# K and O change layout between partition blocks through a scratch in HBM instead of SBUF-to-SBUF transfers

## The edit

Each core gets two scratch tensors in HBM. K: SyncE stores each chunk as soon as it is projected (128 rows of 2 KB), waits until all four stores have landed, and loads four blocks of 32 partitions x 8 KB, read in pieces of 512 bytes. O: four stores, one for each block of partitions, written in pieces of 512 bytes; when they have landed and `oc` is free, four loads of 128 rows of 2 KB, or for the last batch two loads of half the tokens, each after its own two stores. GpSimd issues no transfers any more. Whoever waited for a source to be free now waits for the stores, and whoever waited for data waits for the loads.

```diff
--- before.py
+++ after.py
@@ -81,8 +81,6 @@
 
 
 
-K_REGROUPS = {0: 1, 3: 2, 7: 3}
-OUT_REGROUPS = {5: (0, 0, 4), 9: (1, 0, 4), 13: (2, 0, 3), 14: (2, 3, 5)}
 ADD_AT = {10: [FIRST_O, FIRST_O + 1], 11: [FIRST_O + 2], 12: [FIRST_O + 3], 15: [FIRST_O + 4, FIRST_O + 5]}
 BIAS_AT = {2: (2, 0), 4: (2, 1), 6: (2, 2), 8: (2, 3), 10: (3, 0), 11: (3, 1), 12: (3, 2), 15: (3, 3)}
 
@@ -106,6 +104,8 @@
     x_v = x.rearrange("b (c p) n -> b c p n", p=P)
     out_v = out.rearrange("b (c p) n -> b c p n", p=P)
     wk_v = k_w_t.rearrange("(c p) o -> c p o", p=P)
+    k_scratch = nc.dram_tensor("k_scratch", (B, C, P, N), F32, kind="Internal").ap()
+    o_scratch = nc.dram_tensor("o_scratch", (B, C, P, N), F32, kind="Internal").ap()
 
     with ExitStack() as ctx:
         def sb(name, shape, dtype=F32):
@@ -168,8 +168,8 @@
         kt_landed = sems("kt_landed", B)
         oc_landed = sems("oc_landed", B + 1)
 
-        kt_pool = sems("kt_pool", B)
-        oc_pool = sems("oc_pool", B + 1)
+        k_stored = sems("k_stored", B)
+        o_stored = sems("o_stored", B + 1)
 
         def bank_pair(name):
             return ctx.enter_context(nc.psum_tensor(name, [P, 2, 512], F32))
@@ -180,24 +180,23 @@
         ps_a = bank_pair("ps_a")
 
 
-        REGROUP = [(hh, g) for g in range(G) for hh in range(HC)]
-
-        def share(numbers):
-
-            return [hg for n, hg in enumerate(REGROUP) if n in numbers]
-
-        FOURTH = (3, 7, 11, 15)
-        KT_POOL = [share((2, 5, 7, 10, 13, 15)), share(FOURTH), share(FOURTH), share(FOURTH)]
-        OC_POOL = [share(FOURTH), share(FOURTH), share((2, 5, 8, 11, 14)), share((3, 6, 9, 11, 13, 15))]
-        KT_SP, OC_SP = ([[hg for hg in REGROUP if hg not in taken] for taken in shares] for shares in (KT_POOL, OC_POOL))
-
-        def kt_dma(eng, b, hh, g):
-            return eng.dma_start(kt_in[32 * g:32 * g + 32, b % 2, hh:H:HC, :],
-                                 k_of[b][32 * hh:32 * hh + 32, :, P * g:P * g + P])
-
-        def oc_dma(eng, b, hh, g):
-            return eng.dma_start(oc[32 * hh:32 * hh + 32, :, P * g:P * g + P],
-                                 ot[32 * g:32 * g + 32, b % 2, hh:H:HC, :])
+        def k_store(eng, b, c):
+            return eng.dma_start(k_scratch[b, c], k_of[b][:, c, :])
+
+        def kt_load(eng, b, g):
+            src = k_scratch[b].rearrange("c (h d) n -> d (c h) n", d=D)
+            return eng.dma_start(kt_in[32 * g:32 * g + 32, b % 2, :, :], src[:, :, P * g:P * g + P])
+
+        def o_store(eng, b, g):
+            dst = o_scratch[b].rearrange("c (h d) n -> d (c h) n", d=D)
+            return eng.dma_start(dst[:, :, P * g:P * g + P], ot[32 * g:32 * g + 32, b % 2, :, :])
+
+        def oc_load(eng, b, c):
+            return eng.dma_start(oc[:, c, :], o_scratch[b, c])
+
+        def oc_load_half(eng, b, half):
+            tokens = slice(HALF * half, HALF * half + HALF)
+            return eng.dma_start(oc[:, :, tokens], o_scratch[b].rearrange("c p n -> p c n")[:, :, tokens])
 
         def half_of(g):
             return g * P // HALF
@@ -221,23 +220,31 @@
 
             def regroup_k(b):
 
-                sp.wait_ge(s["proj_out"], C * b + C)
+                for c in range(C):
+                    sp.wait_ge(s["proj_out"], C * b + c + 1)
+                    k_store(sp, b, c).then_inc(k_stored[b], DMA)
+                sp.wait_ge(k_stored[b], C * DMA)
                 if b >= 2:
                     sp.wait_ge(s["kt_ready"], Q * (b - 2) + Q)
-                for hh, g in KT_SP[b]:
-                    kt_dma(sp, b, hh, g).then_inc(kt_landed[b], DMA)
+                for g in range(G):
+                    kt_load(sp, b, g).then_inc(kt_landed[b], DMA)
 
             def regroup_out(b):
 
                 sp.wait_ge(s["ot_ready"], Q * b + Q)
-                if b == 0:
-                    sp.wait_ge(kt_landed[1], len(KT_SP[1]) * DMA)
-                    sp.wait_ge(kt_pool[1], len(KT_POOL[1]) * DMA)
+                for g in range(G):
+                    half = half_of(g) if b == B - 1 else 0
+                    o_store(sp, b, g).then_inc(o_stored[b + half], DMA)
+                if b > 0:
+                    sp.wait_ge(s["split_lo"], C * (B + b))
+                if b < B - 1:
+                    sp.wait_ge(o_stored[b], G * DMA)
+                    for c in range(C):
+                        oc_load(sp, b, c).then_inc(oc_landed[b], DMA)
                 else:
-                    sp.wait_ge(s["split_lo"], C * (B + b))
-                for hh, g in OC_SP[b]:
-                    half = half_of(g) if b == B - 1 else 0
-                    oc_dma(sp, b, hh, g).then_inc(oc_landed[b + half], DMA)
+                    for half in range(2):
+                        sp.wait_ge(o_stored[b + half], G // 2 * DMA)
+                        oc_load_half(sp, b, half).then_inc(oc_landed[b + half], DMA)
 
 
             STORES = [range(0), range(FIRST_O, FIRST_O + C), range(FIRST_O + C, AFTER), range(AFTER, len(ITEMS))]
@@ -423,16 +430,14 @@
             def split_out(b, i):
                 if i == 0:
                     slot_free("o", b)
-                    act.wait_ge(oc_landed[b], len(OC_SP[b]) * DMA)
-                    act.wait_ge(oc_pool[b], len(OC_POOL[b]) * DMA)
+                    act.wait_ge(oc_landed[b], C * DMA)
                 split_high("o", b, i)
 
             def split_last_out(half):
                 b = B - 1
                 if half == 0:
                     slot_free("o", b)
-                act.wait_ge(oc_landed[b + half], len([1 for _, g in OC_SP[b] if half_of(g) == half]) * DMA)
-                act.wait_ge(oc_pool[b + half], len([1 for _, g in OC_POOL[b] if half_of(g) == half]) * DMA)
+                act.wait_ge(oc_landed[b + half], DMA)
                 for i in range(C):
                     split_high("o", b, i, HALF * half, HALF * half + HALF)
 
@@ -446,14 +451,12 @@
                         act.wait_ge(s["wo_lo"], C)
                         act.wait_ge(s["wo_squared"], C)
                     if c == 0 and b == 3:
-                        act.wait_ge(kt_landed[0], len(KT_SP[0]) * DMA)
-                        act.wait_ge(kt_pool[0], len(KT_POOL[0]) * DMA)
+                        act.wait_ge(k_stored[0], C * DMA)
                     dst = k_of[b][:, c, :]
                 else:
                     n = p - FIRST_O
                     if n == 0:
-                        act.wait_ge(kt_landed[B - 1], len(KT_SP[B - 1]) * DMA)
-                        act.wait_ge(kt_pool[B - 1], len(KT_POOL[B - 1]) * DMA)
+                        act.wait_ge(k_stored[B - 1], C * DMA)
                     if n >= 4:
                         act.wait_ge(s["out_ready"], n - 3)
                     dst = yo[:, n % 4, 0:t1 - t0]
@@ -502,11 +505,9 @@
                 b, k = divmod(q, Q)
                 act.wait_ge(s["av_ps"], q + 1)
                 if k == 0 and b == 1:
-                    act.wait_ge(kt_landed[2], len(KT_SP[2]) * DMA)
-                    act.wait_ge(kt_pool[2], len(KT_POOL[2]) * DMA)
+                    act.wait_ge(k_stored[2], C * DMA)
                 if k == 0 and b >= 2:
-                    act.wait_ge(oc_landed[b - 2], len(OC_SP[b - 2]) * DMA)
-                    act.wait_ge(oc_pool[b - 2], len(OC_POOL[b - 2]) * DMA)
+                    act.wait_ge(o_stored[b - 2], G * DMA)
                 nc.scalar.activation(ot[:, b % 2, :, QT * k:QT * k + QT],
                                      ps_a[:, q % 2, :].rearrange("p (t h) -> p h t", h=H),
                                      ACT.Copy).then_inc(s["ot_ready"], 1)
@@ -625,8 +626,7 @@
 
                 b, k = divmod(q, Q)
                 if k == 0:
-                    dve.wait_ge(kt_landed[b], len(KT_SP[b]) * DMA)
-                    dve.wait_ge(kt_pool[b], len(KT_POOL[b]) * DMA)
+                    dve.wait_ge(kt_landed[b], G * DMA)
                 if q >= Q:
                     dve.wait_ge(s["v_ps"], q - Q + 1)
                 nc.vector.tensor_copy(kt[:, QT * k:QT * k + QT, :],
@@ -797,26 +797,6 @@
                                         inv[:, r, :].unsqueeze(2).to_broadcast([P, 32, H]),
                                         ALU.mult).then_inc(s["prob_ready"], 1)
 
-            def regroup_k(b):
-
-                pool.wait_ge(s["proj_out"], C * b + C)
-                if b >= 2:
-                    pool.wait_ge(s["kt_ready"], Q * (b - 2) + Q)
-                for hh, g in KT_POOL[b]:
-                    kt_dma(pool, b, hh, g).then_inc(kt_pool[b], DMA)
-
-            def regroup_out(b, first, end):
-
-                if first == 0:
-                    pool.wait_ge(s["ot_ready"], Q * b + Q)
-                    if b == 0:
-                        pool.wait_ge(kt_landed[1], len(KT_SP[1]) * DMA)
-                        pool.wait_ge(kt_pool[1], len(KT_POOL[1]) * DMA)
-                    else:
-                        pool.wait_ge(s["split_lo"], C * (B + b))
-                for hh, g in OC_POOL[b][first:end]:
```

(13 more changed lines are left out.)

## The computation

```python
def modulated_linear(x, s, aff_w, aff_b, w, b):
    style = s @ aff_w.T + aff_b
    w_mod = w[None, :, :] * style[:, None, :]
    demod = jax.lax.rsqrt(jnp.sum(w_mod * w_mod, axis=2) + EPS)
    w_mod = w_mod * demod[:, :, None]
    return jnp.einsum('bni,boi->bno', x, w_mod) + b
...
kx = modulated_linear(x, s, k_aff_w, k_aff_b, k_w, k_b)      # B, N, F = 32, 512, 512
kx = kx.reshape(B, N, H, D)                                  # H, D = 16, 32
q = k = v = kx
scores = jnp.einsum('bnhd,bnjd->bnhj', q, k) / math.sqrt(D)  # heads against heads, at each token
A = jax.nn.softmax(scores, axis=-1)
out = jnp.einsum('bnhj,bnjd->bnhd', A, v).reshape(B, N, F)
out = modulated_linear(out, s, o_aff_w, o_aff_b, o_w, o_b)
return x + out
```

## Baseline

| | before |
|---|---|
| time, median of 3 runs | 178.86 us (178.66 to 182.19) |
| span of the profiled execution, slowest core | 178.0 us |
| spans of the 8 cores | 174.1 to 178.0 us |
| busy: PE, PEld, DVE | 149.7, 116.0, 134.7 us |
| busy: ACT, POOL | 112.2, 77.4 us |
| chain of waits: DVE, PE, issue, DMA | 44%, 36%, 10%, 5% |
| DMA | 20.30 MB in 21139 packets, 65 GB/s of HBM traffic over the span |

### Profiler output for the unedited kernel

One profiled execution on the slowest core, in us unless ns is written; L12 is line 12 of the kernel. 1 busy time (PEld: TensorE's weight loads), 2 busy tenths in 40 slices (PEclk: granted clock), 3 DMA queues, 4 the chain that ended last, 5 costly groups with the idle time before them and its releaser, 6 DMA issues.

```text
span 178.0 us, 4012 instructions; the slowest of 8 cores (174.1 to 178.0 us)
## 1 busy us (share of the span) xinstructions
PE 149.7 (84%) x1580; PEld 116.0 (65%) x1580; DVE 134.7 (76%) x251; ACT 112.2 (63%) x185; POOL 77.4 (43%) x82
## 2 busy tenths in 40 slices
PE   0255999999999989999998949977966993999993
PEld 0251787668787766677776737754745773788993
DVE  0049548275999999999969999999999779527532
ACT  2056656932549989978894889991778986107000
POOL 8062036870044154447543336975176489330000
PEclk9999999999999999999999999999998798799999
DMA  4999993550027100656506404541012733376322
GB/s 42 272 312 314 284 336 118 103 133 0 0 57 160 30 0 6 145 96 132 104 0 158 85 2 103 108 151 59 0 61 52 154 83 131 92 174 209 118 88 90
DMA packets 21139, 20.30 MB, mean 114 GB/s; under 512 B 2608, under 2 KB 15408, under 8 KB 21120
## 3 DMA queue, kind: packets, MB, share of 16 engines
q1 hardware_dynamic: 19936, 17.62, 37.3%
q0 software_dynamic: 1184, 2.43, 6.2%
HBM read 7.45 MB, written 4.19 MB: 65 GB/s over the span
## 4 chain that ended last, share of the span: by engine, by line
DVE 44%; PE 36%; issue 10%; DMA 5%; ACT 3%; SPq 0%; DVEq 0%
PE ps_p L313 18%; PE ps_a L313 11%; DVE kd L647 11%; DVE split L591 6%; DVE mx L664 6%; DVE ex L671 5%; DMA ot<-in_k_w_t 5%; DVE kt L632 5%; DVE weights L696 4%; PE ps_v L279 2%; PE ps_a L353 2%; DVE wk L584 2%; DVE inv L682 2%; PE ps_s L288 1%; DVE inv L688 1%
## 5 line engine op out<-in xcount | busy, mean ns | idle before, releaser
L795 POOL TENSOR_TENSOR weights<-ex,inv 128x512 f32<-128x512 f32 x16 | 20.1, 1259 | 56.3 <-DVE inv L688 56.3
L313 PE MATMUL ps_p<-split,wo 128*128 128x512 f32 (+1 forms) x168 | 37.7, 375 | 3.1 <-DVE split L591 2.4
L487 ACT ACTIVATE pt<-weights 32x512 f32<-32x512 f32 x60 | 37.5, 625 | 0.5
L313 PE MATMUL ps_p<-split,wk 128*128 128x512 f32 x144 | 37.3, 410 | 0.3 <-DVE split L591 0.3
L313 PEld LDWEIGHTS ps_p<-split,wo 128*128 128x128 f32 x168 | 28.6, 195 | 10.0 <-issue 3.4
L313 PEld LDWEIGHTS ps_p<-split,wk 128*128 128x128 f32 x144 | 27.2, 195 | 9.8 <-DVE split L591 2.4
L647 DVE COPY kd<-kt 32x512 f32<-32x512 f32 x64 | 27.5, 429 | 1.5
L353 PE MATMUL ps_a<-pt,vs 128*32 128x128 f32 x512 | 18.1, 283 | 8.9 <-issue 8.1
L353 PEld LDWEIGHTS ps_a<-pt,vs 128*32 128x32 f32 x512 | 13.8, 112 | 12.7 <-issue 12.7
L476 ACT ACTIVATE ex<-ex 128x512 f32<-128x512 f32 x16 | 10.1, 633 | 17.1 <-DVE ex L671 17.1
L327 PE MATMUL ps_s<-kd,kt 128*32 128x128 f32 x512 | 18.1, 284 | 1.3 <-DVE kd L647 1.0
(11 more groups left out here) (60 smaller groups left out, 212.8 us busy)
## 6 DMA issues: line engine op xcount, KB each, us to landing
xs<-in_x SPq DMA_DIRECT2D x3, 1024.0 KB, 17.7
out<-xs SPq DMA_DIRECT2D x12, 256.0 KB, 2.2
oc<-ot SPq DMA_DIRECT2D x45, 64.0 KB, 2.3
kt_in<-ks SPq DMA_DIRECT2D x22, 64.0 KB, 2.5
oc<-ot POOLq DMA_DIRECT2D x19, 64.0 KB, 2.6
ot<-in_k_w_t SPq DMA_DIRECT2D x4, 256.0 KB, 9.2
xs<-in_x SPq DMA_DIRECT2D x4, 256.0 KB, 9.7
oc<-in_o_w_t SPq DMA_DIRECT2D x1, 1024.0 KB, 16.9
```

The source lines that it names most:

```text
L313: last = nc.tensor.matmul(bank[:, p % 2, 0:t1 - t0], w[:, a, i, P * c:P * c + P], split[:, slot, d, i, t0:t1], start=(i == 0 and a == d), ...
L487: last = nc.scalar.activation(pt[rows, q % 2, :, :, 32 * pair:32 * pair + 32].rearrange("p g u f -> p u g f"), turned[rows, q % 2, :].rear ...
L795: nc.gpsimd.tensor_tensor(prob[:, r, :].rearrange("p (n j) -> p n j", j=H), ex[:, r, :].rearrange("p (n j) -> p n j", j=H), inv[:, r, :].u ...
```

## Measured

The edit cost 2.9% of the run time.

The changed kernel takes 184.91 us (median of 4 runs, 183.56 to 186.66) beside 179.03 us of the kernel before on the same chip: a ratio of 1.029, 95% interval 1.023 to 1.035, so by that ratio it is slower by about 5.2 us. The profiled execution's slowest core, 7, has a span of 183.0 us, and the eight cores 177.7 to 183.0 us.

What follows compares the result with a forecast made beforehand. The prediction took the kernel as bound by VectorE's softmax chain in its middle and TensorE's output projections after 152 us; 178.9 + 0.9 + 3.3 + 0.5 = 183.6 us, so it predicted 183.5 us, range 178.5 to 197.

Steps and rivals of the forecast that it cites:

- K's term: First K regroup: loads land near 41.9 us, 2.2 us later; VectorE's 1.38 us of idling leaves about 0.9 us of loss.
- later K regroups have time: K regroups after the first: they have time, and no loss is charged for them.
- O of batch 1: The tightest O regroup, issued from 107.60 us, used by ScalarE at 117.35: loads land at 121.0, 3.3 us of delay.
- The store trip: First trip of O of batch 1, in 512-byte pieces: 5.5 us of moving plus 2.3 us for landing.
- the load trip: Second trip of O of batch 1, in rows of 2 KB: 3.3 us of moving plus 2.3 us for landing.
- 2.3 us for landing: Each trip of a regroup: landing costs about 2.3 us on top of moving the data.
- O of batch 0: O regroup of batch 0: its two trips just fit, with no delay charged.
- Batch 2: O regroup of batch 2: its two trips just fit, with no delay charged.
- The last batch: Last O regroup: first half lands near 162.5 us instead of 161.51, about 0.5 us past TensorE's need.

## Afterwards

### Why the prediction was right, and where its terms were off

**The cause is the wait between two trips, and neither the traffic nor the engine that issues.** The prediction said that a regroup becomes two trips through the DMA engines, the second issued only when the first has landed. With every store and every load kept, all issued by SyncE, but with no load waiting for a store, the kernel took 1.0029 times the time before (0.9985 to 1.0073), where the change itself took 1.029 (1.023 to 1.035). So the 8.4 MB more read and 8.4 MB more written (HBM went from 7.45 and 4.19 MB to 15.84 and 12.58 MB) and the transfers taken from GpSimd cost, together, nothing that can be measured. Between the mean spans of the cores the change lost 5.1 us. Of these, 1.2, 1.1 and 0.3 us lie where a consumer stands waiting for a load: at the first K and at O of batches 0 and 1. Another 1.0 us lies in steps 8 to 11, where TensorE's clock was low, and 1.5 us at the end, where waits and a low clock come together. That the waits bring on the low clock is not shown: with the wait taken from O's loads alone, steps 8 to 11 still lost 0.6 us and the end 2.6; with it taken from K's loads as well, 0.3 and nothing, but on another chip.

**K's term was too small.** The prediction charged the first K regroup with 0.9 us and gave the later ones time. With K alone through the scratch the kernel lost 1.4%, about 2.5 us, and with K's loads freed of their wait 0.4%. In the kernel with K alone the time to the first softmax step grew by 1.4 us, and steps 0 to 7 by 0.8 us on the mean, because on four cores the first copy of batch 1 stood waiting as well: "later K regroups have time" is the sentence that failed there. In the full change the first K cost 1.2 us and the first copy of batch 1 waited on one core only, for 0.19 us.

**O of batch 1 came as late as forecast, and most of it was given back.** The store trip was put at 7.8 us and took 7.65; the load trip at 5.6 and took 7.1. Each of these terms adds 2.3 us for landing to the moving of the data, though the row it is taken from gives 2.3 us for a whole transfer of 64 KB, so that they came near is in part luck. ScalarE's split started at 121.84 us on core 7, where 121.0 had been forecast, and had waited 3.81 us; the delay charged was 3.3 us, though 121.0 less the 117.35 us of before is 3.65. That delay did not reach the end: the stage grew by only 0.3 us on the mean. In the kernel before VectorE's four splits of this batch fell together with GpSimd's work, and all three operations were slow. Timeline of the kernel before, core 1:

```profile
118.48 5.25 DVE L591 SCALAR_TENSOR_TENSOR split<-oc,style,split 128x512 fp32r<-128x512 f32 x4
```

```profile
119.34 1.73 POOL L824 TENSOR_TENSOR xs<-xs,ks 128x512 f32<-128x512 f32 x1
121.03 1.48 POOL L831 TENSOR_TENSOR xs<-xs,consts 128x512 f32<-128x512 f32 x1
```

In the changed kernel, core 7, GpSimd had finished when the late splits began, and they took 2.74 us for four:

```profile
122.59 2.74 DVE L592 SCALAR_TENSOR_TENSOR split<-oc,style,split 128x512 fp32r<-128x512 f32 x4 [3.95 <-ACT split L412]
```

```profile
119.52 1.26 POOL L804 TENSOR_TENSOR xs<-xs,ks 128x512 f32<-128x512 f32 x1
120.74 1.03 POOL L811 TENSOR_TENSOR xs<-xs,consts 128x512 f32<-128x512 f32 x1
```

The splits took 4.8 to 5.3 us on all eight cores before, and 2.7 to 3.3 after. With no load waiting, so that the splits were on time again, they took 5.1 to 5.3 us, with GpSimd issuing no transfers: it is the delay that took them apart, not the transfers that left GpSimd. The Trainium skill, "SBUF — State Buffer", section "SBUF: two separate sides", says that a VectorE operation with two SBUF inputs and a GpSimd operation that reads SBUF shut each other out of a shared pair of ports for a whole instruction; the split has two SBUF inputs, and the trace agrees with 5.25 against 2.74 us.

The 0.3 us are not the whole price of this delay. On seven of the eight cores step 11 began late, because steps 8 to 11 had lost 1.2 to 1.3 us to the low clock, and that hid a part of it. On core 0, where steps 8 to 11 took 15.98 us, the stage took 12.73 us, beside 11.8 on the seven cores before with steps 8 to 11 of the same length; and with O alone through the scratch and steps 8 to 11 as before, it grew by 1.3 us on the mean.

**O of batch 0 was forecast to fit, and did not.** Its stage grew by 1.1 us on the mean (9.58 to 10.69), and ScalarE waited 0.3 to 1.6 us. The step that failed is the load trip, put at 5.6 us: on core 7 it took 91.94 - 83.72 = 8.2 us, with stores of K in the same queue from 85.51 us. With O alone through the scratch, and so no stores of K, the stage grew by 0.5 us. Without the wait on the stores it was 9.58 us again. Batch 2, forecast to fit as well, was late too: ScalarE waited 1.4 to 3.4 us for it, and on core 1 TensorE 0.65 us for its splits.

**The last batch and the clock.** The prediction charged the end with 0.5 us; it grew by 1.5. On six cores it is 39.7 to 40.7 us, beside 39.2 before. On four of these, 0, 1, 3 and 5, TensorE waits 0.2 to 0.7 us for the first half's splits, as forecast in kind, and on cores 1 to 5 0.3 to 0.9 us for a bank that VectorE frees, which by then stands behind the second half's splits. On cores 6 and 7, where the end is 41.5 and 42.5 us, it does not wait there at all: its groups of 24 matmuls take 3.37 us instead of 3.04. In the windows of core 7 the granted clock stood at 0.81 from 165 us on, between its two levels of 2.4 GHz (1.00) and 1.2 GHz (0.50); TensorE had been busy without a gap from 155 us:

```profile
175.00:180.00 5.00, 4.99 (x38) 4.77 (x36) 1.45 (x3) 0.00 (x0) 0.00 (x0) 0.81 0.27 91
```

Steps 8 to 11 grew by 1.0 us on the mean, and there it is the lower level of the clock. On cores 1 to 7 a group of 12 matmuls takes 3.76 to 4.60 us, beside 3.02 on core 7 of the kernel before; on core 7 of the changed one, the matmuls and the window around them:

```profile
107.56 3.92 PE L320 MATMUL ps_p<-split,wo 128*128 128x512 f32 x12
```

```profile
106.00:109.50 3.50, 3.50 (x37) 2.73 (x33) 3.44 (x6) 3.50 (x7) 0.87 (x1) 0.52 0.43 76
```

In the kernel before this core has 1.00 in that window. From 101 to 106 us TensorE was busy for 2.70 of the 5 us in both kernels. No term of the prediction held either effect of the clock. The kernel before has the longer steps 8 to 11 in one core of eight, and the kernel with no waits in three; what brings them on stays open.

So the direction was right, and by the right mechanism. That the forecast total of 183.5 us came so near is in part luck: K's term was too small, that of O's batch 1 too large, batch 0 and the clock were left out, and these errors nearly cancelled.

The Trainium skill, "DMA: Bandwidth & Descriptors", section "Anatomy of one DMA — SWDGE (gpsimd) path", says of a transfer that GpSimd issues that most of its fixed time is the receipt that the data has landed. In the changed kernel SyncE issues every regroup, and no run here splits a landing into its parts. What the traces show is a median of 2.3 us from issue to landing for SyncE's 64 KB of O before, and of 2.9 to 4.9 us for the stores and loads of 256 KB after, one behind the other.

### What to carry to other kernels

Price a detour through HBM by its two trips in a row, at each place where somebody already stands waiting, before its bytes: here 16.8 MB more of traffic on each core cost nothing that could be measured while no load waited for a store, and with the wait the kernel lost 5 us. To test such a cause, let the loads read something that nobody writes and keep all the traffic, and run the changed kernel again beside it on the same chip, which was not done here. And read a delay through to the next stage before charging it: the late splits ran in half the time because they no longer met GpSimd.

### What the runs showed that was not expected

- VectorE's four splits of 128x512 took 5.25 us beside GpSimd's additions and 2.74 us without them, and GpSimd's additions 1.73 and 1.48 us beside them and 1.26 and 1.03 us without.
- With O's loads freed and K's not, 39 of 64 cores had a mean granted clock below 0.958; with both freed 4 of 72, on another chip. In the first, 24 matmuls took 3.37 us at the end with the granted clock at 0.81, in the second 3.04 with 1.00, with the same work for TensorE. In the changed kernel two cores of a die ended at 0.81 and the other two at 1.00.
- 1 MB of loads in rows of 2 KB took 7.1 to 8.2 us from first issue to use, not less than 1 MB of stores in pieces of 512 bytes, 7.65 us.
